# Edge tables of a graph network: relation products by 64-row halves, and each tile stored in two transfers

### What does this kernel compute?

```
k = _typed_matmul(h, k_linears, node_type).reshape(n, N_HEADS, D_K)      # q and v likewise
q_att = jnp.einsum('nhd,rhde->rnhe', q, relation_att)
v_msg = jnp.einsum('nhd,rhde->rnhe', v, relation_msg)
aw_q_edge = q_att[etype, col_idx]
msg_edge = v_msg[etype, row_idx]
attn_score = jnp.sum(aw_q_edge * k[row_idx], axis=-1)
score = attn_score * (relation_pri[etype] / SQRT_DK)
```

### What does the change do?

`rt` holds only the filled quarters: for each partition (64 of the first head, 64 of the second) 8 relations x 64 columns. A relation product takes one head's 64 partitions of `kv` and of `rt`: even products those of partitions 0 to 63, odd ones those of 64 to 127, each with all 8 relations side by side, again 512 columns into one bank. The program gives such a matmul the piece of the array of 64 rows by 128 columns at row 0 or at row 64. VectorE's copies take the even products, ScalarE's the odd ones, now 8 relations x 64 numbers each, to other places of `tab`. The clearing of `rt` goes, the scaling is done by halves of 64 partitions. The store of `tab` is two transfers of 1 MB, the keys as soon as the first four copies are done, the values after the last, with two semaphores in place of one; `low` and `high` wait for the one before their first copy and for the other before their third.

```diff
--- before.py
+++ after.py
@@ -467,7 +467,7 @@
         wq = sbt("wq", [P, 2, 4, D])
         wv = sbt("wv", [P, 2, 4, D])
         bd = sbt("bd", [P, 2, R, P])
-        rt = sbt("rt", [P, 2, 2, R, P])
+        rt = sbt("rt", [P, 2, 2, R, DK])
         pri = sbt("pri", [P, R * H])
         types = sbt("types", [P, 2, P], I32)
         mask = sbt("mask", [P, 4, P])
@@ -478,8 +478,9 @@
         w_in, w_made, w_turned = sem("tb_weights"), sem("tb_weights_made"), sem("tb_weights_turned")
         types_in, masked, q_made, kv_made, kv_taken = (pair(n) for n in ("types", "masked", "q_made", "kv_made", "kv_taken"))
         mask_made, q_stored = pair("mask_made"), pair("q_stored")
-        q_taken, table_made, low_taken, high_taken, stored = (
-            pair(n) for n in ("q_taken", "table_made", "low_taken", "high_taken", "stored"))
+        q_taken, table_made, low_taken, high_taken = (
+            pair(n) for n in ("q_taken", "table_made", "low_taken", "high_taken"))
+        keys_stored, values_stored = pair("keys_stored"), pair("values_stored")
         zeroed = sem("tb_zeroed")
         dve = sem("tb_chain")
         LOADS = 6 + 1 + 8
@@ -494,13 +495,13 @@
                                  ).then_inc(w_in, 16)
             sp.dma_start(pri[:], w["pri"].rearrange("r h -> (r h)").unsqueeze(0).broadcast_to([P, R * H])
                          ).then_inc(w_in, 16)
-            sp.wait_ge(zeroed, 2)
+            sp.wait_ge(zeroed, 1)
             for cc in range(2):
                 for hh in range(2):
                     a, b = hh * DK, (hh + 1) * DK
                     sp.dma_start(bd[a:b, cc, :, a:b], w["att"][:, 2 * cc + hh].rearrange("r d e -> d r e")
                                  ).then_inc(w_in, 16)
-                    sp.dma_start(rt[a:b, cc, 1, :, a:b], w["msg"][:, 2 * cc + hh].rearrange("r d e -> d r e")
+                    sp.dma_start(rt[a:b, cc, 1], w["msg"][:, 2 * cc + hh].rearrange("r d e -> d r e")
                                  ).then_inc(w_in, 16)
             with sp.Fori(0, NT // 2) as i:
                 for s in range(2):
@@ -516,33 +517,41 @@
                 wait_after(g, q_taken, i, s)
                 g.dma_start(dram["q"][bass.ds(k * P, P), :], q[:, s, :]).then_inc(q_stored[s], 16)
 
+                rows = table[bass.ds(k, 1)].rearrange("t p r n -> (t p) r n")
+                wait_after(g, low_taken, i, s, per=4, less=2)
+                wait_after(g, high_taken, i, s, per=4, less=2)
+                g.dma_start(rows[:, :, 0:D], tab[:, s, :, 0:D]).then_inc(keys_stored[s], 16)
                 wait_after(g, low_taken, i, s, per=4)
                 wait_after(g, high_taken, i, s, per=4)
-                g.dma_start(table[bass.ds(k, 1)].rearrange("t p r n -> (t p) r n"), tab[:, s, :, :]
-                            ).then_inc(stored[s], 16)
+                g.dma_start(rows[:, :, D:2 * D], tab[:, s, :, D:2 * D]).then_inc(values_stored[s], 16)
 
             in_turns(g, NT, 2, ((0, store),))
             for s in range(2):
-                g.wait_ge(stored[s], NT // 2 * 16)
+                g.wait_ge(keys_stored[s], NT // 2 * 16)
+                g.wait_ge(values_stored[s], NT // 2 * 16)
                 g.wait_ge(q_stored[s], NT // 2 * 16)
 
         @block.vector
         def _(v):
             ch = Chain(v, dve)
             v.memset(bd[:], 0.0).then_inc(zeroed, 1)
-            v.memset(rt[:], 0.0).then_inc(zeroed, 1)
             v.wait_ge(w_in, 16 * LOADS)
             for cc in range(2):
                 for half in range(2):
                     b = cc * 2 + half
                     v.wait_ge(w_turned, b + 1)
                     rr = slice(half * 4, half * 4 + 4)
-                    ch.link(v.tensor_scalar(rt[:, cc, 0, rr, :], bank[b][:].rearrange("p (r n) -> p r n", r=4),
-                                            float(DK) ** -0.5, None, ALU.mult))
                     for hh in range(2):
-                        o = rt[:, cc, 0, rr, hh * DK:(hh + 1) * DK]
-                        ph = pri[:].rearrange("p (r h) -> p r h", h=H)[:, rr, 2 * cc + hh:2 * cc + hh + 1]
-                        v.tensor_tensor(o, o, ph.broadcast_to([P, 4, DK]), ALU.mult).then_inc(w_made, 1)
+                        a, z = hh * DK, (hh + 1) * DK
+                        ch.done(v.tensor_scalar(rt[a:z, cc, 0, rr, :],
+                                                bank[b].rearrange("p (r n) -> p r n", r=4)[a:z, :, a:z],
+                                                float(DK) ** -0.5, None, ALU.mult))
+                    ch.settle()
+                    for hh in range(2):
+                        a, z = hh * DK, (hh + 1) * DK
+                        o = rt[a:z, cc, 0, rr, :]
+                        ph = pri[a:z].rearrange("p (r h) -> p r h", h=H)[:, rr, 2 * cc + hh:2 * cc + hh + 1]
+                        v.tensor_tensor(o, o, ph.broadcast_to([DK, 4, DK]), ALU.mult).then_inc(w_made, 1)
 
             def masked_rows(i, s):
                 wait_after(v, types_in, i, s, per=16)
@@ -564,12 +573,13 @@
 
             def low(i, s):
 
-                wait_after(v, stored, i, s, 2, per=16)
                 for n in range(4):
+                    if n % 2 == 0:
+                        wait_after(v, (keys_stored, values_stored)[n // 2], i, s, 2, per=16)
                     wait_after(v, table_made, i, s, per=8, less=7 - 2 * n)
                     kind, cc = n // 2, n % 2
-                    v.tensor_copy(tab[:, s, 0:4, kind * D + cc * P:kind * D + cc * P + P],
-                                  bank[2 + (2 * n) % 6][:].rearrange("p (r n) -> p r n", r=4)
+                    v.tensor_copy(tab[:, s, :, kind * D + cc * P:kind * D + cc * P + DK],
+                                  bank[2 + (2 * n) % 6].rearrange("p (r n) -> p r n", r=R)
                                   ).then_inc(low_taken[s], 1)
 
             in_turns(v, NT, 2, ((1, take_kv), (2, masked_rows), (0, low)))
@@ -582,12 +592,13 @@
                 a.activation(q[:, s, :], bank[0][:, 0:D], ACT.Copy).then_inc(q_taken[s], 1)
 
             def high(i, s):
-                wait_after(a, stored, i, s, 2, per=16)
                 for n in range(4):
+                    if n % 2 == 0:
+                        wait_after(a, (keys_stored, values_stored)[n // 2], i, s, 2, per=16)
                     wait_after(a, table_made, i, s, per=8, less=6 - 2 * n)
                     kind, cc = n // 2, n % 2
-                    a.activation(tab[:, s, 4:8, kind * D + cc * P:kind * D + cc * P + P],
-                                 bank[2 + (2 * n + 1) % 6][:].rearrange("p (r n) -> p r n", r=4), ACT.Copy
+                    a.activation(tab[:, s, :, kind * D + cc * P + DK:kind * D + cc * P + P],
+                                 bank[2 + (2 * n + 1) % 6].rearrange("p (r n) -> p r n", r=R), ACT.Copy
                                  ).then_inc(high_taken[s], 1)
 
             in_turns(a, NT, 2, ((1, take_q), (0, high)))
@@ -622,16 +633,17 @@
             def relate(i, s):
                 wait_after(t, kv_taken, i, s)
                 for m in range(8):
-                    n, half = m // 2, m % 2
+                    n, hh = m // 2, m % 2
                     kind, cc = n // 2, n % 2
-
-                    taken = (low_taken, high_taken)[half]
+                    x, z = hh * DK, (hh + 1) * DK
+
+                    taken = (low_taken, high_taken)[hh]
                     if m < 6:
                         wait_after(t, taken, i, s, 1, per=4)
                     else:
                         wait_after(t, taken, i, s, per=4, less=3)
-                    t.matmul(bank[2 + m % 6][:], kv[:, s, kind, cc, :],
-                             rt[:, cc, kind, half * 4:half * 4 + 4, :].rearrange("p r n -> p (r n)"),
+                    t.matmul(bank[2 + m % 6], kv[x:z, s, kind, cc, :],
+                             rt[x:z, cc, kind].rearrange("p r n -> p (r n)"),
                              start=True, stop=True).then_inc(table_made[s], 1)
 
             in_turns(t, NT, 2, ((1, project), (0, relate)))
```

### Where does the old version spend its time?

The page is one execution under the profiler, slowest core; times in us unless marked ns, Lnnn a source line. Parts: engine busy times, 40 slices in busy tenths (PEclk is TensorE's granted clock), DMA queues, the critical chain, the costliest instruction groups (busy, mean ns, idle before and its releaser), DMA issues. The chain is left out here.

```text
span 9261.4 us, 126698 instructions
## 1 busy us (share of the span) xinstructions
PE 6762.9 (73%) x32435; PEld 5404.1 (58%) x32436; DVE 5283.6 (57%) x10435; ACT 3462.3 (37%) x7697; POOL 4063.9 (44%) x4192
## 2 busy tenths in 40 slices
PE   1899976777777777277966655555543888579999
PEld 1677643555555555166854444444433888558888
DVE  5222297888888888365233333444436999823333
ACT  0111101777777777000211111111113888523333
POOL 0000044777777777011027777777771444200000
PEclk7999988999999999587976566555556999779999
DMA  5333303888888888323131111122223333310000
GB/s 145 119 129 129 140 34 101 256 258 258 256 259 258 258 257 246 87 86 99 60 102 26 26 26 26 39 46 44 44 40 80 113 115 113 115 39 14 11 14 11
DMA packets 480659, 1036.83 MB, mean 112 GB/s; under 512 B 102165, under 2 KB 253250, under 8 KB 479409
## 3 DMA queue, kind: packets, MB, share of 16 engines
q0 software_dynamic: 230144, 650.72, 23.7%
q1 hardware_dynamic: 226737, 363.52, 12.7%
q10 hardware_dynamic: 23680, 21.44, 0.7%
HBM read 844.49 MB, written 197.56 MB: 113 GB/s over the span
## 5 line engine op out<-in xcount | busy, mean ns | idle before, releaser
L747 POOL DMA_INDIRECT ae_kv<-edge_table,ae_index x1664 | 1638.8, 985 | 525.7 <-issue 478.2
L1982 POOL DMA_INDIRECT g_row<-y,g_index x1664 | 1618.2, 972 | 528.2 <-issue 506.2
L2001 PE MATMUL psum<-g_row,g_hot 128*128 128x64 f32 x3328 | 670.0, 386 | 846.7 <-issue 776.7
L2001 PEld LDWEIGHTS psum<-g_row,g_hot 128*128 128x128 f32 x3328 | 650.2, 297 | 886.0 <-issue 800.4
L965 PE MATMUL psum<-ae_kv,ae_edge_hot 128*128 128x266 f32 x3328 | 858.4, 402 | 332.2 <-DVE ae_kv L826 297.3
L965 PEld LDWEIGHTS psum<-ae_kv,ae_edge_hot 128*128 128x128 f32 x3328 | 601.4, 190 | 582.3 <-issue 380.0
L934 PE MATMUL psum<-ae_q,ae_node_hot 128*128 x3328 | 780.7, 388 | 67.9 <-ACT ae_node_hot L914 35.8
L934 PEld LDWEIGHTS psum<-ae_q,ae_node_hot 128*128 128x128 f32 x3328 | 620.6, 191 | 167.1 <-issue 88.8
L2530 POOL TENSOR_TENSOR gn_tile_hot<-iota,gn_cols 128x400 f32<-128x400 f32 x392 | 390.6, 1018 | 618.6 <-DVE gn_spread L2609 508.0
L2753 ACT ACTIVATE em_h<-psum,em_affine 128x256 f32<-128x256 f32 x800 | 408.2, 560 | 625.6 <-PE psum L2705 441.2
L2162 DVE TENSOR_TENSOR g_acc<-g_acc,g_step_sums 128x64 f32 x832 | 187.9, 226 | 728.4 <-ACT g_step_sums L2078 500.1
(11 more groups left out here) (496 smaller groups left out, 13458.3 us busy)
## 6 DMA issues: line engine op xcount, KB each, us to landing
ae_node_hot<-rel_rows SPq DMA_DIRECT2D x208, 512.0 KB, 5.8
edge_table<-tb_tab POOLq DMA_DIRECT2D x50, 2048.0 KB, 7.5
gn_row<-source_places SPq DMA_DIRECT2D x196, 512.0 KB, 3.6
ae_kv<-edge_table,ae_index POOLq DMA_INDIRECT x1664, 4.5
g_row<-y,g_index POOLq DMA_INDIRECT x1664, 2.5
ln_x<-x SPq DMA_DIRECT2D x20, 640.0 KB
aa_rows<-node_sums SPq DMA_DIRECT2D x50, 133.0 KB, 2.1
queries<-tb_q POOLq DMA_DIRECT2D x50, 128.0 KB
```

The lines of the kernel that those rows point to most:

```text
L747: g.indirect_dma_start(out=kv[:, s, n, :], out_offset=None, in_=dram["table"], in_offset=bass.IndirectOffsetOnAxis(ap=index[:, s, n:n + 1] ...
L1982: g.indirect_dma_start(out=row[:, m, n, :], out_offset=None, in_=table, in_offset=bass.IndirectOffsetOnAxis(ap=index[:, m, n:n + 1].bitcas ...
L2001: ins = t.matmul(bank[m][:, n // 2 * W:(n // 2 + 1) * W], hot[:, m, n, :], row[:, m, n, :], start=n % 2 == 0, stop=n % 2 == 1)
```

### How fast was the old version?

| what | us |
|---|---|
| median of 3 runs | 9261.4 |
| profiled execution, its own time | 9263.25 |
| its span | 9261.4 |
| TensorE busy over the span | 6762.9 (73%) |
| TensorE busy in the loop, 600 to 800 | 200.00 of 200.00 |
| stage of the edge tables, first DMA issue to the next stage's first | 234.95 to 1153.85 |

### What did the forecast say?

TensorE, busy 200 of 200 us, was taken to bound the stage. Savings of 74.4 us in the loop, 5.5 at the end and 0.5 at the head sum to 80.4, giving 9181 us, range 9155 to 9265.

### What happened to the run time?

Run time went down by 1.1%.

The changed kernel takes 9159.3 us (median of 4 runs, 9157.3 to 9163.2) against 9261.4 (9252.0 to 9261.9): a ratio of 0.9893, with an interval of 0.9876 to 0.9910. 102 us are gone. The forecast was 81 us, 9181, with 9155 to 9265 as its range. The direction and the mechanism were right; the saving was larger than its terms.

The account below looks back on a forecast made before the run.

Parts of the forecast that it names:

- A half product alone is no quicker: Relation products: taken one after another, the 64-row products save nothing, still 2 passes of 0.43 us each.
- The slots: Relation products of a tile: with halves overlapping and starts in program order, 16 passes take 9 slots, 3.87 us.
- The estimate of 1.54 times: Relation products: the skill page's tile figures, carried to two tiles, give 1.54 times, 4.5 us for a tile's products.
- The wait for VectorE's first copy: Product 6 waits for its bank until the copy ends at 3.57 us; about 0.8 us a tile, fully on the path.
- The change between array and halves: Around a tile's relation products: two changes, the one in hidden under the wait, the one out paid at 0.23 us.
- The sum of the loop: A tile's products fall from 6.87 to 5.32 us, 1.55 saved; over 48 tiles 74.4 us.
- The end of the stage: Last two tiles: products and copies end 5.6 us earlier, data last until 18 against 23.5 us; some 5.5 us saved.
- The head: Stage start: clearing the relation table goes, at most 0.85 us won, smaller scalings take some back; 0.5 us saved.
- No overlap: Relation products: all 8 run in line, 16 slots, with two changes a tile; 9281, or 9258 with changes free; chance 0.16.
- partial overlap: Relation products: halves overlap but 16 passes take 13 to 15 slots; 9224 at 14, 9203 at 13; chance 0.08.
- draining at every change of half: Relation products: each starts only after the other half's has ended, costing 103 us, 9361; chance 0.06.
- the copy binds nothing: Relation products: no wait for VectorE's copy, 9 slots and one change, 4.10 us a tile; 9122; chance 0.04.

Follow-up runs that it names:

- halves apart: Changed kernel with a tile's four products of rows 0 to 63 first, then the four of rows 64 to 127; 9208.7 us, ratio 0.9940.
- one store: Changed kernel with each tile stored in a single transfer of 2 MB again, after its last copy; 9154.4 us, ratio 0.9881.
- split only: Kernel before, products of 128 rows, with only the store split into keys and values; 9265.7 us, ratio 0.9994.
- early-copy kernel: Changed kernel with VectorE's first copy of a tile moved ahead of its masked rows, behind the mask; 9119.2 us, ratio 0.9845.
- three and three: Changed kernel with products ordered three lower half, three upper, one lower, one upper; 9176.0 us in one run, beside 9252.6 for the kernel before.
- two and two: Changed kernel with products ordered two lower half, two upper, two lower, two upper; 9200.0 us, ratio 0.9931.

### Why was the prediction right, and where it was too small?

- **What bounds the stage.** Right: TensorE had no idle time, and all but a few us of the gain came from its products. Making VectorE's order kinder to a product that does not wait changed nothing (1.0001).
- **A half product alone is no quicker.** Right: 0.43 us a pass until the other half starts, in the kernel with the halves apart.
- **The slots.** This step was mis-sized. I let starts stay in program order, so that only the second pass of a product runs beside the first of the next: 9 slots for 8 products, and 3 for the last two. Passes of the other half start up to four passes ahead of their turn, so a pair of neighbours takes 2 slots: 8, and 2 for the last two. That is 0.43 us a tile, 21 us in all, the largest part of the miss. The estimate of 1.54 times that stands beside this step in the prediction was lower still: two passes in every slot are twice.
- **The wait for VectorE's first copy.** Right in place and cause. Counted from where the products could start at once, 564.10 (the projections' last record ends at 560.53 + 3.74 = 564.27, is 0.28 long and takes a slot of 0.11), the copy ends at 3.56 us, with 3.57 forecast. The restart took 0.06 us, matmul and weight load together, where I had added 0.12 and 0.11; with the 0.01 of the copy's end this is 0.18 too much, less 0.10 by which the first pass behind the wait is longer. The 0.11 was read in a stream that runs, where a weight load goes ahead of its matmul; behind the wait both records start at 567.72.
- **The change between array and halves.** 0.19 us measured against 0.23 taken. That the change into the halves hides under the wait for the copy holds: the period has the one out of them and the 0.10 of the restart. The Trainium skill ("TensorEngine Tiling (Array Packing)", "Key Properties") says that a change of mode drains the engine. The trace shows no idle time of TensorE at the change: the first products' record starts at 564.19, before the projections' last one ends (564.27). Which share of the 0.19 us is a drain, if any, the runs don't show.
- **The sum of the loop.** Products and changes 6.87 - 2.14 = 4.73 us a tile, with 5.32 forecast: 0.59, of which 0.43 + 0.08 + 0.04 are the three points above. The 0.04 that stays is as much as the wait of the tile shown (0.68) is above the mean (0.64). 48 x 0.59 = 28 us.
- **The end of the stage.** 3.7 us instead of 5.5. The copies did end 5.9 us earlier. The last landing came at 18.6 us, with 18 forecast and 23.5 before: 0.6 of the miss. The other 1.2 lie behind the landing, 1.1 of them in GpSimd's longer DRAIN, which the forecast had at nothing; with one store the end is 4.95 us earlier than before.
- **The head.** From its first DMA to the first products 54.92 us, 55.09 before: 0.2 instead of 0.5, and not for the reason given. The transposes of TensorE start 18.04 us after the first DMA in both kernels, so the clearing that is gone won nothing there. From them to the first projections it takes 10.57 us instead of 8.92: the two scalings of 64 partitions take 0.87 us, more than the 0.69 of the one of 128, since half the partitions save no time. This loss of 1.65 us was covered by chance: the first two groups of queries ran 1.92 us faster, at a granted clock that came back to 1.00 sooner in this execution (280 to 283 us: 1.00, 0.87 before; 278 to 280: 1.00, 0.50 before). The kernel split only, with the head of before and its second queries as fast as here (3.72 us), needs 35.0 us from the transposes to the first products, the changed one 36.9. Kernels with this same head took up to 60.5 us here, so a gain of this size can't be told in one profile.
- **The total.** 74.4 + 28.3 in the loop, 3.7 and 0.2 make 106.6 us, which is what the stage measures; 102 of them are in the medians.
- **The rivals.** No overlap, partial overlap and draining at every change of half all fell with the windows of one slot, in each of which two passes start. The rival in which the copy binds nothing is what the early-copy kernel makes true: I had priced it at 9122, and it measures 9119. That they are so close is in part luck: in the profiled run its stage is 148 us shorter than before, where the price had 139, and the medians are only 142 apart.

### What carries over to other kernels?

A product over half the rows costs as much as one over all; what pays is a neighbour in the other half, and the order alternating between the halves is what gives it one: with the halves four products apart nearly half of the gain is lost. When TensorE gets shorter, look at once at the next engine's program order: a copy that stood behind unrelated work had 1.6 us to spare before and was 0.8 us late after. Count a change between whole array and halves at 0.2 us and keep products of one kind together. A transfer split in two to start sooner has a price of its own at the end of a stage, here 1.1 us.

### What did the runs show of the hardware that was not expected?

- Passes in different halves do not start in program order. In three orders a pass of the other half started beside the one that stood four passes ahead of it: the ninth with the fifth (halves apart, 1.8 us after the first product's start), the seventh with the third (three and three, 0.97 us), the fifth with the first (two and two, at once). The signals that a product is done still come in program order: ScalarE, idle, waited until 570.55 for a product whose last pass ended at 569.66 (halves apart).
- A change between whole array and 64-row pieces costs 0.19 us, the mean of both ways, about half of it a late start and half a longer first pass. A restart behind a wait of 0.6 us within the halves also makes the first pass 0.10 us longer.
- TensorE's clock stayed at 1.00 through the loop with 8 us of 200 idle, and with the relation products' passes on 64 rows in pairs.
- Stores of 1 KB runs took 13% more DMA time than of 2 KB runs.
- GpSimd's DRAIN at the end of the stage took 1.54 us in the kernels with two stores of 1 MB a tile and 0.40 in those with one of 2 MB.
